# The second attention of a two-layer block: stacked operands and two score products

## The chip, the cores and the metric

The kernel runs on one NeuronCore of a Trainium2 chip. The metric is the device time of one execution in microseconds. Names of engines as the profile has them: PE is TensorE (PEld its weight loads), DVE is VectorE, ACT is ScalarE, POOL is GpSimd, SP is SyncE, which here only issues DMAs.

## What is computed

Two layers, each a cross attention and a mixture-of-experts MLP, over 16 batches of 100 tokens with 512 channels; the context has 361 positions per batch. The first attention is linear, the second is the one that the change is about. It has 16 query heads of 32 channels and 4 groups of keys and values, a mask over positions, and a position bias with a slope per head. Cut to what matters:

```python
q = (x1 @ Wq).reshape(B, 100, 16, 32);  k, v = (ctx @ Wk, ctx @ Wv)   # 4 groups of 32
scores = einsum(q, k[group of head]) / sqrt(32) + slope[h] * (position - token)
scores = where(mask, scores, very negative)
out = softmax(scores, over 361 positions) @ v[group of head]          # 100 x 512
x = x + tanh(gate) * (out @ Wo)
```

## The kernel before

Everything is on one core, and the order of the work is written out by hand for each engine; engines meet at counting semaphores. Matrix products are made in fp16 with a high and a low half of each operand, in three passes (`PASSES`: high by high, high by low, low by high); `product` (L1611 to L1616) is the helper of all 512-deep products, so L1616 stands for many stages. Tokens are in 13 tiles of 128 for the layers, in chunks of 400 (`CW`) for query products and in batches of 100 for attention. PSUM has eight banks of 512 f32 words a partition.

The stage in question follows the last block of the first MLP. In that block's tail (`norm_after`, L1850 on) the residual is added and normalised tile by tile: DVE adds and measures, POOL raises to the power -1/2 (L589), ACT normalises (L737), PE turns (L1629), ACT and DVE make the high and low columns (L742, L1104). After the transposes of tile 9, `first_queries` gives PE the first chunk of query products. The other three chunks follow (`queries1`), and their halves are written by ACT (L955) and DVE (L1551) as a matrix `q1T`, channels on partitions.

Then the batches, in loops of two. ctxT of a batch (722 KB) comes by SP (L568), ACT makes its high half (L960), POOL the low one (L689). `keys1` is one product of 12 matmuls, `values1` three products of 12 each, both to bank 7. ACT (L965) and DVE (L1558) split the keys per group, ACT copies values (L969, L970). POOL copies the queries of a batch per head group to 32 partitions (L696, eight copies), and the mask to rows 64 to 95 (L700); slopes and positions are in rows 32 and 33 (`ALIBI`), so mask and bias enter the score product itself. `heads` then does, for each of 16 heads: `scores` (L1954), three passes of 100 tokens by 361 positions; the maximum by DVE (L1582); the exponent by ACT with that maximum as bias and the sum as a second output (L979); `turn`, three f32 transposes by PE (L1960); a copy by DVE (L1574); `weigh`, three f32 matmuls of 32 columns with the turned weights as the stationary operand (L1969, each in two instructions). Scores of head h+2 are made before head h is turned, in three banks. At the end of a batch DVE divides (L1565, L1568), PE turns the result (L1650) and ACT and DVE write the columns for the output projection (`project_out`, L1653), whose first product ends the stage.

Of the kernel before, what the change touches and what calls it, by code (L numbers as in the profile page):

```python
# [26 lines left out]
P = 128  # L27
# [8 lines left out]
NCH = 4  # L36
# [50 lines left out]
ALIBI, MASKED, NMASK, FAR = HD, 64, 32, 60000.0  # L87
QS = 1.0 / (WS * HD ** 0.5)
K_AT, V_AT = 4, 11
PREFETCH = (3, 6, 9)  # L90
RANKS_AT = 3
NS = 3
LAG = 4
STORED = 3
# [63 lines left out]
def build(nc, a, out, stop=4):  # L158
    with ExitStack() as ctx:
# [54 lines left out]
        nmax = cols[:, 53:53 + NS]  # L214
        den1 = [cols[:, 16:32], cols[:, 56:72]]
# [33 lines left out]
        used[0] = shared_end  # L249
        k1 = [[carve(NG * SK // 2, F16, "p (g s) -> p g s", g=NG) for _ in range(2)] for _ in range(2)]  # L250
        q1 = [[carve(NH * S // 2, F16, "p (h s) -> p h s", h=NH) for _ in range(2)] for _ in range(2)]
        v1 = [carve(3 * P, F32, "p (t c) -> p t c", t=3) for _ in range(2)]
        pr = [carve(3 * P, F32) for _ in range(NS)]
        pT = [carve(3 * S, F32, "p (t s) -> p t s", t=3) for _ in range(2)]
        mask8 = carve(B * SK // 4, U8, "p (b s) -> p b s", rows=slice(MASKED, MASKED + NMASK), b=B)
        q1T = [big[:, h * KC * TP // 2:(h + 1) * KC * TP // 2].bitcast(F16).rearrange("p (m t) -> p m t", m=KC) for h in range(2)]
        mask16 = big[MASKED:MASKED + NMASK, KC * TP:KC * TP + B * SK // 2].bitcast(F16).rearrange("p (b s) -> p b s", b=B)
# [40 lines left out]
        xn_d = nc.dram_tensor("xn_d", (TP, D), F32, kind="Internal").ap()  # L298
        ys_d = nc.dram_tensor("ys_d", (NTILE * SLOTS, D), F32, kind="Internal").ap()
# [45 lines left out]
        mask_loaded, aug_zero, nmax_ready = sem("mask_loaded"), sem("aug_zero"), sem("nmax_ready")  # L345
        q1_ready = sem("q1_ready")
        copied = sem("copied")
        q1T_ready, mask_ready = sem("q1T_ready"), sem("mask_ready")
        exp_done, pT_ready = sem("exp_done"), sem("pT_ready")
# [35 lines left out]
        for b in range(B):  # L385
# [7 lines left out]
            if b + 2 < B:  # L393
                linear("kT", b + 2, K_BANKS)
        SOFTMAX = ([(f"s{h}", h % NS) for h in range(NH)] + [(f"pT{h}", (3, 6)[h % 2]) for h in range(NH)]
                   + [("k", 7), ("v", 7), ("o", 4), ("oT", 5)])
# [5 lines left out]
        Q_BANKS = ((0, 1, 2, 3), (0, 1, 6, 7))  # L402
        for layer in range(2):
# [3 lines left out]
            plan["att", layer] = banks((LINEAR, SOFTMAX)[layer], (1, B)[layer], other=((), (0, 1, 2, 3, 4, 6))[layer])  # L407
# [10 lines left out]
        for layer in range(2):  # L418
            hi["ln", 2 * layer] = hi_done.span(TT)
            hi["q", layer] = hi_done.span((1, NCH)[layer], (NCH * (KC + NPAIR), KC)[layer])  # L420
            hi["kT", layer] = hi_done.span(B, (KC, NG)[layer])
            hi["oT", layer] = att_hi.span(B)
            hi["ln", 2 * layer + 1] = hi_done.span(TT)
# [55 lines left out]
        ZEROED = pr + [v for pair in k1 + q1 for v in pair]  # L479
        N_ZERO = len(ZEROED) + 2  # L480
# [3 lines left out]
        def _(sp):  # L484
# [72 lines left out]
            if stop >= 3:  # L557
                sp.dma_start(ctx_f, a["ctxT"][0]).then_inc(ctx_loaded, 16)
                sp.wait_ge(phase, 5)
                sp.dma_start(mask8, a["mask_b"]).then_inc(mask_loaded, 16)  # L560
                sp.wait_ge(aug_zero, N_ZERO)
                for par in range(2):
                    for h in range(2):
                        sp.dma_start(q1[par][h][ALIBI:ALIBI + 2], a["q_aug"][h]).then_inc(mask_loaded, 16)
                    sp.dma_start(k1[par][0][ALIBI:ALIBI + 2], a["k_aug"]).then_inc(mask_loaded, 16)
                with sp.Fori(1, B) as b:
                    sp.wait_ge(ctx_split, b + B)
                    sp.dma_start(ctx_f, a["ctxT"][b]).then_inc(ctx_loaded, 16)  # L568
# [15 lines left out]
        def _(pool):  # L584
# [84 lines left out]
            if stop >= 3:  # L669
                powers(2)  # L670

                for v in ZEROED:
# [1410 lines left out]
```

## Time and profile before

| what | value |
|---|---|
| median of 3 runs | 2102.76 us (2101.98 to 2106.15) |
| the profiled execution, its own time | 2103.53 us |
| its span, first to last instruction | 2101.5 us |
| granted TensorE clock, mean | 0.971 of 2.4 GHz |
| PE busy | 1920.3 us, 91%, 16171 matmuls |
| PEld busy | 1344.7 us, 64% |
| DVE busy | 1218.4 us, 58% |
| ACT busy | 832.5 us, 40% |
| POOL busy | 449.5 us, 21% |

The busy share of an engine says how much of the span it had an instruction in work, not that it set the end. Matmuls are pipelined and their ends are modelled, so that the distance from the start of one group to the start of the next says more than a printed duration. In the timelines a line is: start, length, engine, line, operation, output<-input, shapes, count, and in brackets the idle time before it and who ended it.

### The profile page before, as it was taken

What the parts mean: (1) busy time and instruction counts of PE and PEld (TensorE: products, weight loads), DVE (VectorE), ACT (ScalarE), POOL (GpSimd) and SP (SyncE); (2) the same over time, 40 slices, a digit from 0 to 9 for tenths busy, and PEclk for the clock granted to TensorE, in tenths of its full rate; (3) what the DMA queues carried; (4) which work ended last, traced back from release to release, by engine and by line L of the source; (5) the groups of instructions that cost most, each with busy time, mean ns of one, the idle gap of its engine ahead of it and who ended that gap; (6) DMA issues with size and microseconds to landing.
All of it is one profiled execution on the core that took longest, in us unless ns stands there. A gap on an engine that the chain in (4) does not pass through costs nothing.

```text
span 2101.5 us, 41682 instructions
## 1 busy us (share of the span) xinstructions
PE 1920.3 (91%) x16171; PEld 1344.7 (64%) x16171; DVE 1218.4 (58%) x2201; ACT 832.5 (40%) x1597; POOL 449.5 (21%) x492
## 2 busy tenths in 40 slices
PE   2989999999999999789978899999999989999987
PEld 1456666664657777545434688888885547777743
DVE  5645555555556666432565477766766566666644
ACT  3422122113336666422223455555553315666620
POOL 0011111103121111100154333333312222111033
PEclk9999999998999999899989999999999999999999
DMA  5010101102236667330030011000002116666534
GB/s 178 1 43 30 43 30 33 41 2 96 101 99 244 249 249 245 134 111 14 21 114 5 29 39 34 28 28 28 28 0 83 58 74 241 246 238 240 178 105 131
DMA packets 52965, 204.60 MB, mean 97 GB/s; under 512 B 10700, under 2 KB 15564, under 8 KB 46712
## 3 DMA queue, kind: packets, MB, share of 16 engines
q1 hardware_dynamic: 28104, 146.31, 19.3%
q0 software_dynamic: 10560, 34.61, 5.8%
q10 hardware_dynamic: 14192, 22.11, 2.8%
q8 instruction: 83, 1.36, 0.3%
q14 instruction: 26, 0.21, 0.0%
HBM read 171.95 MB, written 31.06 MB: 97 GB/s over the span
## 4 chain that ended last, share of the span: by engine, by line
PE 74%; DVE 9%; ACT 9%; issue 4%; DMA 2%; ACTq 1%; POOL 1%; DVEq 0%; POOLq 0%; SPq 0%
PE psum L1616 48%; PE psum L1969 5%; PE psum L1850 5%; PE psum L1954 5%; PE psum L1960 3%; DVE work L1484 3%; ACT work L889 2%; PE psum L1739 2%; ACT big L894 2%; PE psum L1724 2%; DMA big<-ys_d,offset 2%; DVE work L1419 1%; PE psum L1750 1%; ACTq L761 1%; ACT work L979 1%
## 5 line engine op out<-in xcount | busy, mean ns | idle before, releaser
L1616 PE MATMUL psum<-big,work 128*128 128x256 f16 (+1 forms) x2880 | 321.2, 273 | 27.4 <-DVE work L1484 24.1
L1616 PEld LDWEIGHTS psum<-big,work 128*128 128x128 f16 (+1 forms) x2880 | 289.9, 106 | 67.6 <-issue 42.6
L1616 PE MATMUL psum<-nT_hi,work 128*128 128x400 f16 (+1 forms) x1088 | 213.3, 338 | 20.9 <-DVE work L1419 20.0
L979 ACT ACTIVATE work<-psum,cols 100x361 f32<-100x361 f32 x256 | 143.6, 564 | 109.5 <-DVE cols L1582 108.2
L1850 PE MATMUL psum<-work,big 128*128 128x512 f16 (+3 forms) x663 | 155.9, 395 | 32.4 <-DVE x L1467 21.1
L1969 PEld LDWEIGHTS psum<-work 128*100 128x100 f32 (+1 forms) x1536 | 166.5, 168 | 14.2 <-DVE work L1574 5.0
L1582 DVE TENSOR_REDUCE cols<-psum 100x1 f32<-100x361 f32 x256 | 134.1, 528 | 70.3 <-PE psum L1954 63.4
L1616 PEld LDWEIGHTS psum<-nT_hi,work 128*128 128x128 f16 (+1 forms) x1088 | 110.2, 102 | 99.7 <-DVE work L1419 21.0
L1616 PE MATMUL psum<-work,wproj 128*128 128x361 f16 x960 | 159.4, 322 | 11.8 <-issue 5.3
L1969 PE MATMUL psum<-work 128*100 128x32 f32 (+1 forms) x1536 | 166.8, 245 | 1.1 <-DVE work L1574 0.2
L1616 PE MATMUL psum<-wproj,work 128*128 128x512 f16 (+3 forms) x1152 | 163.5, 302 | 2.9 <-DVE work L1558 2.9
L1894 PE MATMUL psum<-work,big 128*128 128x512 f16 (+1 forms) x720 | 162.5, 379 | 1.2 <-DVE big L1497 1.2
L1954 PE MATMUL psum<-work 128*100 128x361 f16 x768 | 161.0, 326 | 0.7 <-ACT work L970 0.6
L1850 PEld LDWEIGHTS psum<-work,big 128*128 128x128 f16 (+3 forms) x663 | 66.6, 102 | 116.9 <-issue 29.6
L1616 PEld LDWEIGHTS psum<-work,wproj 128*128 128x128 f16 x960 | 92.9, 99 | 69.5 <-issue 7.1
L1616 PEld LDWEIGHTS psum<-wproj,work 128*128 128x128 f16 (+1 forms) x1152 | 96.2, 109 | 63.0 <-DVE work L1558 3.4
L1484 DVE SCALAR_TENSOR_TENSOR work<-wproj,work 128x1408 f16<-128x1408 f32 (+1 forms) x60 | 100.0, 1670 | 61.2 <-ACT work L889 61.2
L1574 DVE COPY work<-psum 128x300 f32<-128x300 f32 x256 | 118.8, 464 | 26.6 <-PE psum L1960 18.6
L1484 DVE SCALAR_TENSOR_TENSOR work<-work 128x1408 f16<-128x1408 f32 (+1 forms) x60 | 100.1, 1669 | 57.7 <-ACT work L889 57.4
L1960 PE MATMUL psum<-ident,work 100*128 100x100 f32 x768 | 117.3, 262 | 8.5 <-ACT work L979 7.1
L636 POOL TENSOR_TENSOR work<-work 128x1444 f16<-128x1444 f32 x16 | 46.8, 2928 | 363.8 <-ACT work L800 363.8
L1894 PEld LDWEIGHTS psum<-work,big 128*128 128x128 f16 (+1 forms) x720 | 68.1, 97 | 80.1 <-DVE big L1497 20.4
(187 smaller groups left out, 3030.3 us busy)
## 6 DMA issues: line engine op xcount, KB each, us to landing
wproj<-in_w_expert SPq DMA_DIRECT2D x20, 2176.0 KB, 8.5
work<-in_w_expert SPq DMA_DIRECT2D x20, 2176.0 KB, 8.5
work<-in_ctxT SPq DMA_DIRECT2D x32, 722.0 KB, 4.1
ys_d<-big ACTq DMA_DIRECT2D x40, 512.0 KB, 2.9
xn_d<-norm SPq DMA_DIRECT2D x26, 256.0 KB, 2.0
big<-in_w_attn SPq DMA_DIRECT2D x6, 1024.0 KB, 12.8
work<-in_w_shared SPq DMA_DIRECT2D x2, 2176.0 KB, 8.5
x<-in_x SPq DMA_DIRECT2D x2, 1536.0 KB, 9.1
```

The costliest lines, as they stand in the source:

```text
L636: nc.gpsimd.tensor_tensor(ctx_p[b % 2][1], ctx_f, ctx_p[b % 2][0], ALU.subtract).then_inc(ctx_split, 1)
L889: nc.scalar.activation(wsp[par][0][:, p0:p1], wstage[staged][:, p0:p1], ACT.Copy, scale=WS).then_inc(gw_hi, 1)
L979: nc.scalar.activation(pr[h % NS][0:S, 0:SK], psum[0:S, pl.bank(f"s{h}"), 0:SK], ACT.Exp, bias=nmax[0:S, h % NS:h % NS + 1], accum_out=den ...
L1484: nc.vector.scalar_tensor_tensor(out=wsp[par][1][:, p0:p1], in0=wstage[staged][:, p0:p1], scalar=WS, in1=wsp[par][0][:, p0:p1], op0=ALU.mu ...
L1574: nc.vector.tensor_copy(pT[h % 2], psum[:, pl.bank(f"pT{h}"), 0:3 * S].rearrange("p (t s) -> p t s", t=3)).then_inc(pT_ready, 1)
L1582: nc.vector.reduce_max(nmax[0:S, h % NS:h % NS + 1], psum[0:S, h % NS, 0:SK], AX_X, negate=True).then_inc(nmax_ready, 1)
L1616: ins = nc.tensor.matmul(dst, stationary(sh, k), moving(mh, k), start=n == 0, stop=n == total - 1)
L1850: ins = nc.tensor.matmul(psum[0:tn, 4 + t % 4, :], hT[sh][0:mn, m, t * P:t * P + tn], wsp[par][mh][0:mn, 2 * bn + m * D:2 * bn + (m + 1) * D],
L1894: ins = nc.tensor.matmul(psum[:, 4 + q, :], hg[sh][0:mn, m, q * P:(q + 1) * P], w[mh][0:mn, 2 * GN + m * D:2 * GN + (m + 1) * D], start=n ...
L1954: ins = nc.tensor.matmul(psum[0:S, h % NS, 0:SK], q1[par][sh][:, h, :], k1[par][mh][:, h // 4, :], start=n == 0, stop=n == 2)
L1960: ins = nc.tensor.transpose(psum[:, pl.bank(f"pT{h}"), t * S:(t + 1) * S], pr[h % NS][0:S, t * P:(t + 1) * P], ident[0:S, 0:S])
L1969: ins = nc.tensor.matmul(psum[0:S, 4, h * HD:(h + 1) * HD], pT[h % 2][0:tn, t, :], v1[par][0:tn, t, (h // 4) * HD:(h // 4 + 1) * HD], star ...
```

## The change

The second attention is rewritten; the other stages stay.

- Queries, keys, mask, slopes, positions and the maximum are stacked along the contraction: rows 0 to 31 high by high, 32 to 63 high by low, 64 to 95 low by high, then one mask row, four rows of position terms and two of the maximum, 103 rows (`AUG`). So a score product is one pass instead of three.
- The stack is built by DMA: `queries1` issues 12 DMAs per chunk of 400 tokens from a staging tile to `Q1`, which holds all heads and tokens; `keys1` 12 DMAs per batch from `kst` to one of three `k1`. POOL writes only the mask row.
- Scores are made twice. `largest(b, i)`: for a pair of heads, tokens on partitions, one pass each into banks 5 and 6; DVE takes the negated maximum of both in one instruction. `bounded` limits it, `maxima` turns it by PE into bank 7, ACT and DVE split it into halves and SP sends them by two DMAs to the two maximum rows of `Q1`. `scores(b, g)`: for a group of four heads, positions on partitions, three matmuls of 128 positions by 400 columns into banks 0 to 2; ACT takes one exponent over the three banks, which already is the transposed matrix that `weigh` needs.
- `weigh` has 33 columns per head, the last one of ones, so that the sum of a row comes out of the product (banks 3 and 4).
- The maxima of batch b+1 are made between the groups of batch b. Keys and values are made two batches ahead, the context is loaded to one buffer and split into two pairs of halves. The loops over batches are unrolled.
- `first_queries` now makes keys and values of batch 0, whose context is loaded and split in the block before (`context1(0)` at unit 7 by ACT, `context1` after powers 0 and 4 by POOL, `context1(1)` by ACT at step 5).

The core of the diff, first the order by PE:

```diff
-                    scores(0)
-                    scores(1)
-                    for h in range(NH):
-                        if h + 2 < NH:
-                            scores(h + 2)
-                        if h >= 2:
-                            weigh(h - 2)
-                        turn(h)
...
+                def largest(b, i):
+                    n = b * NPAIR + i
...
+                        pe.wait_ge(m_read, n)
...
+                    for r in range(2):
+                        h = 2 * i + r
+                        ins = nc.tensor.matmul(psum[0:S, 5 + r, 0:SK], Q1[0:AUG, h, b * S:(b + 1) * S], k1[b % 3][0:AUG, h // 4, 0:SK],
...
+                def scores(b, g):
...
+                        pe.wait_ge(exp_done, n)
+                    if g == 0:
+                        pe.wait_ge(m_loaded[b % 2], 32 * (b // 2 + 1))
+                    for t in range(3):
+                        ins = nc.tensor.matmul(psum[:, t, 0:4 * S], k1[b % 3][0:AUG, g, t * P:(t + 1) * P], Q1[0:AUG, 4 * g:4 * g + 4, b * S:(b + 1) * S],
...
+                queries1(0)
+                keys1(1)
+                values1(1)
+                queries1(1)
+                for c in range(2, NCH):
+                    queries1(c, lambda m: largest(0, (c - 2) * KC + m))
+                maxima(0)
+                largest(1, 0)
+                largest(1, 1)
+                for b in range(B):
+                    after, later = b + 1 < B, b + 2 < B
+                    scores(b, 0)
+                    if after:
+                        largest(b + 1, 2)
+                    if b:
+                        weigh(b - 1, 3)
...
+                        largest(b + 1, 3)
...
+                        keys1(b + 2)
...
+                        largest(b + 1, 4)
+                    scores(b, 1)
...
+                        largest(b + 1, 5)
+                    weigh(b, 0)
...
+                        largest(b + 1, 6)
+                    if b:
+                        turn(b - 1)
...
+                        largest(b + 1, 7)
+                    scores(b, 2)
+                    weigh(b, 1)
...
+                        maxima(b + 1)
...
+                        values1(b + 2)
+                    scores(b, 3)
...
+                        largest(b + 2, 0)
+                    weigh(b, 2)
...
+                        largest(b + 2, 1)
+                weigh(B - 1, 3)
+                turn(B - 1)
```

`values1(b)` for b of 2 and more goes to bank 7 and waits for `m_low` of batch b-1, the end of the reading of the turned maxima. DVE, in its order:

```diff
+                for b in range(B):
+                    if b + 1 < B:
+                        largest(b + 1, 2)
+                    if b:
+                        quotient1(b - 1, 1)
...
+                        largest(b + 1, 3)
+                        largest(b + 1, 4)
...
+                        keys1(b + 2)
...
+                        for i in range(5, NPAIR):
+                            largest(b + 1, i)
+                        bounded(b + 1)
+                    if b:
+                        columns1(b - 1)
+                    quotient1(b, 0)
...
+                        maxima(b + 1)
...
+                        largest(b + 2, 0)
+                        largest(b + 2, 1)
```

ACT and SP:

```diff
+                columns_hi(2, lambda j: context1(1) if j == 5 else None)
+                keys1(0)
+                values1(0)
+                queries1(0)
+                keys1(1)
+                values1(1)
+                context1(2)
+                for c in range(1, NCH):
+                    queries1(c)
+                maxima(0)
+                for b in range(B):
+                    exponents(b, 0)
...
+                        context1(b + 3)
...
+                        keys1(b + 2)
+                    exponents(b, 1)
+                    if b:
+                        columns1(b - 1)
+                    exponents(b, 2)
...
+                        maxima(b + 1)
...
+                        values1(b + 2)
+                    exponents(b, 3)
...
+                def queries1(c):
+                    sp.wait_ge(q1_low, KC * (c + 1))
+                    for r in range(4):
+                        for to, h in ((KHI, 0), (KLO, 0), (KHI2, 1)):
+                            sp.dma_start(Q1[to:to + HD, :, c * CW:(c + 1) * CW].rearrange("p (m r) t -> p m r t", r=4)[:, :, r, :],
+                                         qst[c % 2][h][HD * r:HD * (r + 1)]).then_inc(q1_loaded[c % 2], 16)
...
+                queries1(0)
+                keys1(1)
+                context1(2)
+                queries1(1)
...
+                queries1(2)
...
+                context1(3)
+                queries1(3)
+                maxima(0)
+                for b in range(B):
+                    if b + 2 < B:
+                        keys1(b + 2)
+                    context1(b + 4)
+                    if b + 1 < B:
+                        maxima(b + 1)
```

## Rows read from the trace of the kernel before

**Rows 1.** Chain that ended last, in order of time: start, length, what.

```profile
1124.32 8.12 PE psum L1616 x48
...
1200.17 2.03 PE psum L1616 x36
...
1215.05 1.87 PE psum L1616 x12
...
1559.46 2.01 PE psum L1616 x36
...
1591.40 15.97 PE psum L1616 x60
```

**Rows 2.** Stretches: length, busy PE, PEld, DVE, ACT, POOL, clock, DMA share, GB/s.

```profile
1101.00:1124.30 23.30, 20.78 (x113) 11.31 (x112) 18.52 (x42) 10.91 (x18) 3.48 (x5) 1.00 0.00 1
1124.16:1181.53 57.37, 43.88 (x254) 25.87 (x251) 16.45 (x32) 15.88 (x31) 28.30 (x25) 0.88 0.05 17
1181.53:1591.40 409.87, 398.05 (x3856) 355.49 (x3857) 284.92 (x620) 222.52 (x634) 126.27 (x150) 0.98 0.08 26
1283.39:1308.77 25.38, 24.73 (x245) 22.11 (x245) 17.84 (x39) 13.99 (x40) 8.42 (x11) 1.00 0.09 29
```

**Rows 3.** Timeline of PE within the first batch.

```profile
1186.76 0.45 PE L1960 MATMUL psum<-ident,work 100*128 100x100 f32 x3
1187.05 0.63 PE L1954 MATMUL psum<-work 128*100 128x361 f16 x3
1187.52 0.64 PE L1969 MATMUL psum<-work 128*100 128x32 f32 x6
1187.99 0.46 PE L1960 MATMUL psum<-ident,work 100*128 100x100 f32 x3
```

**Rows 4.** Groups of one batch (1285 to 1310.64): busy, mean ns, idle before.

```profile
L979 ACT ACTIVATE work<-psum,cols 100x361 f32<-100x361 f32 x16 | 9.0, 564 | 6.5 <-DVE cols L1582 6.4
...
L1582 DVE TENSOR_REDUCE cols<-psum 100x1 f32<-100x361 f32 x17 | 8.9, 528 | 5.7 <-PE psum L1954 5.1 <-ACT work L979 0.4
...
L689 POOL TENSOR_TENSOR work<-work 128x1444 f16<-128x1444 f32 x1 | 2.9, 2927 | 15.3 <-ACT work L960 15.3
...
L960 ACT ACTIVATE work<-work 128x1444 f16<-128x1444 f32 x1 | 1.4, 1416 | 0.0
...
L1568 DVE TENSOR_TENSOR norm<-psum,cols 100x512 f32<-100x512 f32 x1 | 0.7, 693 | 0.1
...
L813 ACT ACTIVATE nT_hi<-psum 128x400 f32 x1 | 0.5, 493 | 0.0
```

**Rows 5.** Timeline of all engines, first exponent to first transpose.

```profile
1184.55 0.19 ACT L979 ACTIVATION_READ_ACCUMULATOR work<-psum,cols 100x1 f32 x1
...
1184.79 0.29 PEld L1960 LDWEIGHTS psum<-ident,work 100*128 100x128 f32 x3 [2.02 <-ACT work L979]
```

**Rows 6.** Timelines of POOL, ACT and PE in the preparation.

```profile
1121.96 0.69 POOL L589 TENSOR_TENSOR rstd<-rstd,mhalf 128x2 f32<-128x2 f32 x1 [4.82 <-DVE rstd L1090]
...
1122.25 1.06 ACT L742 ACTIVATE nT_hi<-psum 128x512 f16<-128x512 f32 x2
...
1125.68 1.52 ACT L737 ACTIVATE norm<-x,nmr,rstd 128x512 f32<-128x512 f32 x2 [2.37 <-DVE nmr L1097]
...
1170.55 3.66 PE L1616 MATMUL psum<-work,wproj 128*128 128x361 f16 x12 [4.98 <-POOL work L689]
```

**Rows 7.** Timelines: DMA issues by SP, and POOL behind the last of them.

```profile
889.41 5.09 SPq L510 DMA_DIRECT2D work<-in_w_shared  x4
...
1142.58 0.25 SPq L565 DMA_DIRECT2D work<-in_k_aug  x1
...
1144.18 5.00 POOL L681 TENSOR_SCALAR big<-work 32x5776 f16<-32x5776 uint8 x1 [3.14 <-DMA work<-in_k_aug]
```

**Rows 8.** DMA issues: KB each, median us from issue to landing.

```profile
work<-in_ctxT SPq DMA_DIRECT2D x32, 722.0 KB, 4.1
...
work<-in_w_shared SPq DMA_DIRECT2D x9, 256.0 KB, 6.4
```

More of the change, by code:

```diff
@@ new lines, in keys1, with maxima @@
+                def keys1(b):
+                    if b >= 3:
+                        sp.wait_ge(s_full, (b - 2) * NG)
+                    sp.wait_ge(k_low, b + 1)
+                    for g in range(NG):
+                        for to, h in ((KHI, 0), (KLO, 1), (KHI2, 0)):
+                            sp.dma_start(k1[b % 3][to:to + HD, g, 0:SK], kst[b % 2][h][HD * g:HD * (g + 1)]).then_inc(k_loaded[b % 2], 16)
+                def maxima(b):
+                    sp.wait_ge(m_low, b + 1)
+                    for h in range(2):
+                        sp.dma_start(Q1[AT_MAX + h:AT_MAX + h + 1, :, b * S:(b + 1) * S], mrow[b % 2][h]).then_inc(m_loaded[b % 2], 16)
@@ L1003, in _, with maxima @@
-                att_columns(pl, B - 1)
+                        if c >= 2 and m == 0:
+                            act.wait_ge(q1_loaded[c % 2], 16 * 12 * (c // 2))
+                        nc.scalar.activation(qst[c % 2][0][:, m, :], psum[:, pl.bank(f"q{m}"), 0:CW], ACT.Copy, scale=QS).then_inc(hi_done.sem, 1)
+                def maxima(b):
+                    act.wait_ge(mT_full, b + 1)
+                    if b >= 2:
+                        act.wait_ge(m_loaded[b % 2], 32 * (b // 2))
+                    nc.scalar.activation(mrow[b % 2][0], psum[0:NH, 7, 0:S], ACT.Copy).then_inc(m_hi, 1)
@@ L1594, in _, with keys1 @@
[L1594 to L1601 removed]
+                def keys1(b):
+                    dve.wait_ge(k_hi, b + 1)
+                    nc.vector.scalar_tensor_tensor(out=kst[b % 2][1], in0=psum[:, (5, 5, 7)[min(b, 2)], 0:SK], scalar=1.0 / WS,
+                                                   in1=kst[b % 2][0], op0=ALU.mult, op1=ALU.subtract).then_inc(k_low, 1)
@@ L1988, in heads, with turn @@
-                    weigh(NH - 2)
-                    weigh(NH - 1)
-                keys1(0)
-                values1(0)
-                heads(0, 0, False, True)
-                with pe.Fori(0, B // 2 - 1) as j:
-                    heads(j * 2 + 1, 1, True, True)
-                    heads(j * 2 + 2, 0, True, True)
-                heads(B - 1, 1, True, False)
-                att_transposes(1, pl, B - 1)
+                    ins.then_inc(pv_full, 1)
+                def turn(b):
+                    pe.wait_ge(norm_ready.sem, norms["att", 1].at(b))
+                    pe.wait_ge(k_low, min(b + 3, B))
+                    for k in range(KC):
+                        ins = nc.tensor.transpose(psum[:, 7, k * S:(k + 1) * S], norm[b % 2][0:S, k * P:(k + 1) * P], ident[0:S, 0:S])
+                    ins.then_inc(oT_full, 1)
```

472 lines of the change are left out of this document (265 added, 207 removed).

## The prediction

> **What bounds the kernel now.** I read the chain that ended last first: most of it is TensorE work, and the second attention stands in it as lines L1969, L1954 and L1960 beside L1616. So I followed that chain, and TensorE, in order of time. The stage that the change touches runs from the first query product after the last block of the first MLP (1124.16 us) to the first output projection (1591.40), 467.2 us [rows 1, 2]. The table of stretches shows how it divides: 57.4 us of preparation (1124.16 to 1181.53) in which TensorE is busy 43.9, then 409.9 us of heads in which it is busy 398.1, at a granted clock of 0.98 [rows 2]. The batches repeat: the value products of the next batch start at 1200.17 in the first batch and at 1559.46 in the fifteenth, 14 periods in 359.3 us, 25.66 us each [rows 1]. In one such period VectorE is busy 17.8, ScalarE 14.0 and GpSimd 8.4 of 25.4 us, TensorE 24.7 [rows 2]. So the loop is bound by TensorE's own stream; the time follows what that stream holds, as long as no other chain takes its place.
>
> **What a head costs now.** In the undisturbed stream one head is three f32 transposes, a start-to-start slot of 0.29 us (1186.76 to 1187.05); three f16 passes of scores, 0.47 (to 1187.52); six weight-load and matmul pairs for the values, 0.47 (to 1187.99) [rows 3]. The printed durations are longer, since matmuls overlap; slots add up, durations don't. 16 x (0.47 + 0.47 + 0.29) = 19.7, keys 1.87, values 2.03 [rows 1], four output transposes 0.4: 24.0. The rest up to 25.66 is the turn of the loop and waits.
>
> **The loop after the change, TensorE's slots per batch.** Scores for the maximum: 16 single passes of 0.47 / 3 = 0.155, 2.5 us. Scores turned: 12 matmuls with 400 moving columns; 48 such took 8.12 us, 0.169 each [rows 1], 2.0 us. The three transposes per head go (4.7 us) because the second product already has positions on partitions. Values: 96 matmuls of the same stationary shape, 7.5 us; the column of ones makes 33 moving columns of 32. That is unshown; bounds 0 (the weight loads set the pace) and 1/32 of 7.5 = 0.2 us. I take 0, the slot of the same stationary shape, and leave 3 us for the whole loop to the range. Keys 1.87, values 2.03, output transposes 0.4, the turned maxima 0.1. Sum 16.4 us.
>
> **Its waits.** I wrote one steady batch out from the engines' orders in the diff, zero at scores(b, 0). Hops: the last matmul ends 0.16 after its slot, an engine follows 0.05 later (ScalarE done at 1184.74, transpose 1184.79 [rows 5]); I allow 0.05 to 0.15. A maximum over two banks reads 722 elements: 361 take 0.53 and a multiplication of 512 takes 0.69 [rows 4], about 1.06 ns an element, so 0.53 + 0.38 = 0.91 us. Banks 5 and 6 are one buffer, so pair n+1 waits for that read; a pair needs some 1.2 us, and where only a 0.5 us group stands between two pairs TensorE stops: pairs 1 to 2 (0.7), 4 to 5 (0.7, VectorE is late by the quotient), 6 to 7 with only the output transposes between (0.8). The others have 1.9 us of values or keys between and cost nothing; without that cover each would cost 0.8. Last, values1(b+2) writes bank 7, where the turned maxima lie, and waits for m_low: transposes end, ScalarE copies 0.25, VectorE has quotient1(b, 0) first (reciprocal 0.2, half of the 0.69 multiplication [rows 4], hops), then 0.2: 1.2 us. Everything of TensorE queues behind it. Stalls 3.4, so a period of **19.8 us**.
>
> Who is late next? VectorE: 8 x 0.91 = 7.3 for maxima, keys 0.53 (one instruction for four), quotient 1.2, columns 0.56, small ones 0.4: 10 us. ScalarE: an exponent over three banks is not in the trace. Lower bound by the slope of the copies (0.49 for 400 elements, 1.42 for 1444, 0.89 ns each [rows 4]) from 0.56 at 361: 1.3 us; upper in proportion, 1.87. I take 1.3, as the 0.56 has a fixed part; four 5.2 us, context 1.4, keys 0.5, values 0.7, rest 0.8: 8.6. Even 1.87 is just ready for the next scores. GpSimd keeps 2.93 for the context [rows 4] and a mask copy of as many elements as now, and sheds its eight query copies, so it stays below its 8.4. SP: twelve key DMAs, context, two maxima. Small issues take 0.25 us [rows 7], 0.27 allowed: keys from 7.5 (k_low) to 10.9, context 11.3, landing 4.1 later [rows 8] at 15.4; maxima leave at 14.7. The last of the small DMAs was issued at 1142.58 and GpSimd, waiting for it, began at 1144.18 [rows 7]: 1.6 us. So maxima arrive near 17.3 and scores(b+1, 0) comes at 19.8: 2.5 us to spare. Bounds for that landing are 1.6 and the 6.4 of the 256 KB DMAs behind larger ones [rows 8]; the maxima are 3 KB, so I stay at the low end, and the high end (+2.3 a batch) goes into the range. The pieces are 200 bytes. The Trainium skill (DMA: Bandwidth & Descriptors, Specifications) says that below 512 bytes a transfer does a read-modify-write; no row prices it, and the slack would take a landing half as long again.
>
> **The preparation.** The first query chunk (8.1 us) in the tail gives way to keys and values of batch 0 (3.9 us), whose context is prefetched: ScalarE's copy of 1.4 us stands in the last block, where it waits for TensorE most of the time, and costs nothing. GpSimd's second context subtraction (2.93) stands ahead of power(2, 5): ScalarE makes its half at 1122.8 to 1124.2 (after the first column copy of 1122.25), GpSimd ends at 1127.1, and the power of 1121.96 comes at 1127.2 [rows 6]; the scale it feeds was used at 1125.68, so the tail's last tiles come 2.5 us later. But TensorE is then no longer in an 8 us chunk when tile 10 is due: 10 and 11 are turned near 1130, tile 12 by 1132.6 (some 3 us sooner than now), and phase 6 releases SP near 1134. TensorE: queries(0) 1132.6 to 1141.7, keys and values of batch 1 to 1145.6, queries(1) to 1153.7. SP meanwhile: 12 keys, 21 constants (four of 256 pieces, 0.45 each; the rest 0.27), 12 queries at 0.35, 12 keys, then context 2: issued at 1153, there at 1157.3. ScalarE's in-order stream has context1(2) ahead of the copies of queries(1), so these start at 1158.7 and their banks come free at 1160: TensorE idles 6.3 us, where it used to idle 5.0 for a context [rows 6] later on. That restart is slow: twelve matmuls took 3.66 [rows 6] instead of 1.87, +1.8, here and again below. Then eight products and eight maxima pairs, 18.7 us and the ramp, to 1182. The last low halves at 1183, 12 DMAs (4.2), the maxima's two (0.6) behind them in SP's queue, landing 2: scores(0, 0) at **1190**, with +2 for the clock after this second gap. So the preparation becomes 68 us from 57.4.
>
> **Sum.** 68 + 14 x 19.8 (batches 0 to 13) - 1.9 (no values of a batch before the first) + 14.0 (batch 14: no keys, no values, no wait for bank 7, two pairs fewer) + 14.7 (batch 15: scores 2.0, values of five groups 9.4, output 0.5, waits for exponents, quotient and columns about 2.8) = 372.0 us, against 467.2: -95.2. The profiled span 2101.5 becomes 2006.3; the profiled run's own time was 2.0 more than its span (2103.5) and the median 0.8 below that: **2007.5 us**.
>
> **Rivals.**
> (1) The DMA queue becomes the bound, the case that ends **slower**. Speaking for it: four issues behind a large one took 5.09 us in the first MLP, 1.27 each [rows 7]. Then SP holds keys until 7.5 + 12 x 1.1 = 20.7, context's 4.1 us of transfer goes ahead of the maxima, and scores(b+1, 0) starts at 27: loop 378, preparation some 90, ends 29: 497, +30, **2132 us**. At 1 us per DMA it is level with before, below 0.5 it costs nothing. Against it: those carried 64 to 256 KB each, keys 23 KB.
> (2) TensorE's clock falls in the loop. It would be busy 16.4 of 19.8 us, 83%, in pieces with gaps of 0.7 to 1.2 us. Speaking against: from 1101 to 1124.3 it was busy 20.8 of 23.3 us (89%), with its waits between the groups, and the granted clock was 1.00 [rows 2]. The product after the 5 us gap took 3.66 instead of 1.87, as at the 1.2 GHz level [rows 1, 6]. With half of the loop so, a batch is 26.4 us and the stage 468: **2104**, no change; with all, slower. The Trainium skill (TensorE: Matmul & The Clock Gate, A second HAM failure mode: psum-queue depth-cycling) describes just such micro-idles between bank groups as enough to make the clock swing; the row bears this out only at 89%.
> (3) The exchange is a few us late in each batch as with the 6.4 us landing above, or with ScalarE's exponents at 1.87 and copies queued behind them: +2.3 to 3 a batch, 14 times, with the preparation's DMAs at twice the assumed 0.35 a few us more: **2045**, 2035 to 2065.
>
> **Chances.** Forecast (1985 to 2035) 0.72; rival 3, 0.13; rival 1, 0.08; rival 2, 0.05 (0.02 of it level); better than 1985 0.02. Forecast and rival 3 up to 2060 make the range 1985 to 2060. A run tells 0.2%, 4 us, from no change; faster 0.87, within 0.02, slower 0.11.
>
> **What would show it.** The value products of successive batches 19.8 us apart; pair 2, 5 and 7 and the value product as the places where TensorE waits, each on VectorE; no wait for m_loaded; exponents of 1.3 us; maxima of 0.9; first scores near 1190 with one idle of about 6 us behind ScalarE's context and one of 6 behind the query DMAs. Key DMA issues of over 0.5 us, or a granted clock under 0.95 in the loop, would make it wrong.

## The result, and the profile after

The changed kernel takes 2122.38 us, the kernel before 2102.77, measured side by side: a ratio of 1.0082, 95% interval 1.0066 to 1.0098. The forecast was 2007.5, with 0.11 left for slower. Ratios and intervals leave out an execution in a slower state; experiments 11 and 12 had one each, which their medians include. The profiled execution after took 2122.48 us, its span is 2120.7, and the mean granted clock of TensorE fell from 0.971 to 0.926.

The time is lost where the change was made. The first query product of before stood at 1124.16; the first output projection starts at 1611.44, in before at 1591.40 [rows 1]. That is 20.0 us later, about what the whole kernel lost (19.6). Yet TensorE's work did get less: 1881.0 us busy after 1920.3.

Stretches of the changed kernel: length, busy time of each engine, granted clock, DMA share, GB/s. The first two are preparation and heads, to be read against the second and third of [rows 2]; the last two lie in the fifteenth and sixteenth batch.

```profile
1127.25:1220.84 93.59, 50.79 (x324) 29.67 (x322) 30.47 (x43) 17.21 (x33) 14.67 (x15) 0.79 0.42 81
1220.84:1611.44 390.60, 351.57 (x2715) 290.41 (x2716) 146.51 (x242) 123.49 (x150) 57.53 (x27) 0.78 0.12 34
1560.00:1580.00 20.00, 18.09 (x100) 14.40 (x99) 8.25 (x14) 4.53 (x5) 0.00 (x0) 0.58 0.00 1
1580.00:1600.00 20.00, 20.00 (x112) 18.36 (x112) 1.56 (x6) 5.55 (x5) 0.00 (x0) 0.50 0.01 1
```

Counted as the forecast counted (preparation from 1124.16), the preparation took 96.7 us where I had 68, and the heads 390.6 where I had 304.0 (372.0 - 68): 28.7 + 86.6 = 115.3 us, the whole miss (2122.4 - 2007.5 = 114.9).

**The preparation.** Timeline of SP's DMA issues, the queue that builds the stacks, and below it the timeline of ScalarE and TensorE behind it (start, length, engine, line, what; in brackets the idle time and who ended it).

```profile
1138.41 7.59 SPq L595 DMA_DIRECT2D work<-wproj  x12
1146.05 2.57 SPq L609 DMA_DIRECT2D big<-in_q_aug  x4
...
1150.18 5.60 SPq L617 DMA_DIRECT2D work<-in_k_aug  x4
...
1159.83 2.45 SPq L617 DMA_DIRECT2D work<-in_k_aug  x4
1162.33 0.68 SPq L618 DMA_DIRECT2D work<-work  x1
1163.05 7.81 SPq L586 DMA_DIRECT2D big<-work  x12
1170.91 7.57 SPq L595 DMA_DIRECT2D work<-wproj  x12
1178.52 0.58 SPq L580 DMA_DIRECT2D work<-in_ctxT  x1
```

```profile
1182.95 1.41 ACT L891 ACTIVATE work<-work 128x1444 f16<-128x1444 f32 x1 [32.52 <-DMA work<-in_ctxT]
1185.51 1.49 PE L1724 MATMUL psum<-nT_hi,wproj 128*128 128x400 f16 x4 [27.54 <-DVE work L1637]
...
1195.06 0.51 PE L2080 MATMUL psum<-work,big 103*100 103x361 f16 x2 [2.33 <-DVE work L1644]
...
1211.68 0.25 PE L2093 MATMUL psum<-ident,work 100*16 100x100 f32 x1 [2.04 <-DVE work L1648]
...
1220.84 1.16 PE L2107 MATMUL psum<-big,work 103*128 103x400 f16 x3 [6.95 <-DMA big<-big]
```

Most issues cost SP 0.61 to 0.65 us: twelve key DMAs 7.59, twelve query DMAs 7.81, four with broadcast constants 2.57. The first four of the keys' constants took 5.60, 1.4 each. In all 57 issues stand ahead of the context of batch 2 and hold it until 1178.52. ScalarE, in order, has the copy of that context ahead of the copies of queries(1), so the banks stay taken, and TensorE idles 27.5 us where I had 6.3.

**The loop.** First the chain that ended last, in order of time: the value products, once a batch. Between the second and the last line lie twelve batches: (1552.76 - 1266.02) / 12 = 23.9 us each, forecast 19.8, before 25.66 [rows 1].

```profile
1240.64 4.02 PE psum L1724 x36
1266.02 3.83 PE psum L1724 x36
1289.68 3.76 PE psum L1724 x36
...
1552.76 3.83 PE psum L1724 x36
```

TensorE's waits between 1240 and 1560 (line, releaser, us in total, times, longest):

```profile
PE psum L2080 <- DVE work L1644: 21.4, 39, 0.7
PE psum L1724 <- DVE big L1652: 11.2, 14, 0.8
```

Groups of the batch from 1289.68 to 1313.32 (busy, mean ns of one, idle before), against [rows 4]:

```profile
L1644 DVE TENSOR_REDUCE work<-psum 100x2 f32<-100x722 f32 x8 | 7.3, 909 | 11.6 <-PE psum L2080 11.6
L1053 ACT ACTIVATE work<-psum,work 128x1200 f32<-128x1200 f32 x4 | 5.0, 1262 | 3.5 <-PE psum L2107 3.5
```

These are the waits that were forecast, at the places forecast and no longer than forecast, and the two durations fit (0.91 and 1.3 us). What didn't fit is the speed of the matmuls themselves. Timeline of TensorE, the same 24 value products early in the loop and at its end:

```profile
1245.85 2.23 PE L2125 MATMUL psum<-wproj,work 128*100 128x33 f32 x24
1247.91 0.49 PE L2080 MATMUL psum<-work,big 103*100 103x361 f16 x2
...
1580.11 4.09 PE L2125 MATMUL psum<-wproj,work 128*100 128x33 f32 x24
```

Four heads take 2.06 us from start to start in the first (1245.85 to 1247.91), and the second prints 4.09 us where the first prints 2.23, at a granted clock of 0.50, the 1.2 GHz level. In the steady loop the low level falls elsewhere: the f32 products of the heads mostly run at full speed, and the f16 products that make keys and values from the context stand almost wholly at the low level, with the clock back at full as they end. Those 12 key products print 3.52 us where the same 12 at full speed print 2.03 (at 1127.25), the 36 value products 3.3 to 3.8 where before had 2.03 [rows 1]. Together that is some 3 us a batch. The f32 value products of four heads, and the key products behind them:

```profile
1298.04 2.23 PE L2125 MATMUL psum<-wproj,work 128*100 128x33 f32 x24
...
1300.59 3.52 PE L1724 MATMUL psum<-work,wproj 128*128 128x361 f16 x12
```

After the last of these f16 groups the clock falls once more at about 1563 and stays at 0.50 to the end of the heads. Over 300 us of the loop it is 0.84; in before it was 0.98. Stretch of the changed kernel, and the same one of before (PE alone):

```profile
1240.00:1540.00 300.00, 269.42 (x2230) 0.84 0.14 42
```

```profile
1240.00:1540.00 300.00, 293.97 (x2861) 0.98 0.08 27
```

### The profile page after: what moved, and what is told of

Same layout as the page of the kernel before. It is cut to its first block, busy times and chain, and to the rows that moved or that the text cites. A ratio compares the mean times of both kernels' runs of the same rounds, so it can differ in the third digit from the quotient of the medians.

```text
span 2120.7 us, 37130 instructions
## 1 busy us (share of the span) xinstructions
PE 1881.0 (89%) x15099; PEld 1283.9 (61%) x15099; DVE 1095.2 (52%) x1834; ACT 737.0 (35%) x1117; POOL 368.1 (17%) x359
## 3 DMA queue, kind: packets, MB, share of 16 engines
q1 hardware_dynamic: 46658, 156.16, 21.5%
## 4 chain that ended last, share of the span: by engine, by line
PE 71%; DVE 12%; ACT 7%; issue 3%; DMA 2%; SPq 2%; ACTq 1%; POOL 1%; DVEq 0%; POOLq 0%
PE psum L1724 47%; PE psum L2125 7%; PE psum L1958 5%; DVE work L1566 3%; PE psum L2080 3%; ACT work L955 2%; PE psum L1847 2%; DVE work L1644 2%; ACT big L960 2%; DMA big<-ys_d,offset 2%; PE psum L1832 2%; PE psum L2107 1%; DVE work L1501 1%; PE psum L1858 1%; ACTq L819 1%
## 5 line engine op out<-in xcount | busy, mean ns | idle before, releaser
L1644 DVE TENSOR_REDUCE work<-psum 100x2 f32<-100x722 f32 x128 | 116.3, 909 | 175.4 <-PE psum L2080 174.5
L1724 PE MATMUL psum<-wproj,work 128*128 128x512 f16 (+3 forms) x1152 | 182.6, 332 | 11.2 <-DVE big L1652 11.2
L1724 PE MATMUL psum<-work,wproj 128*128 128x361 f16 x960 | 172.6, 339 | 7.1 <-issue 5.3
L2125 PEld LDWEIGHTS psum<-wproj,work 128*100 128x100 f32 (+1 forms) x1536 | 171.1, 192 | 4.6 <-issue 2.0
L2125 PE MATMUL psum<-wproj,work 128*100 128x33 f32 (+1 forms) x1536 | 167.4, 271 | 0.0
L1724 PEld LDWEIGHTS psum<-wproj,work 128*128 128x128 f16 (+1 forms) x1152 | 113.7, 130 | 74.1 <-DVE big L1652 14.3
L1724 PE MATMUL psum<-nT_lo,work 128*128 128x400 f16 (+1 forms) x544 | 117.1, 339 | 0.0
L1053 ACT ACTIVATE work<-psum,work 128x1200 f32<-128x1200 f32 x64 | 80.7, 1261 | 86.6 <-PE psum L2107 86.6
L704 POOL TENSOR_TENSOR work<-work 128x1444 f16<-128x1444 f32 x16 | 46.8, 2927 | 364.0 <-ACT work L858 364.0
L740 POOL TENSOR_TENSOR work<-work 128x1444 f16<-128x1444 f32 x16 | 46.7, 2919 | 325.1 <-ACT work L891 325.1
L667 POOL COPY offset<-source 128x2 uint32 (+1 forms) x40 | 14.9, 373 | 486.5 <-PE psum L1977 380.4
```

Of the source, the lines that this page charges most:

```text
L704: nc.gpsimd.tensor_tensor(ctx_p[b % 2][1], ctx_f, ctx_p[b % 2][0], ALU.subtract).then_inc(ctx_split, 1)
L740: nc.gpsimd.tensor_tensor(ctx_p[b % 2][1], ctx_f, ctx_p[b % 2][0], ALU.subtract).then_inc(ctx_split, 1)
L1053: nc.scalar.activation(PT[g % 2].rearrange("p t j s -> p t (j s)"), psum[:, 0:3, 0:4 * S], ACT.Exp, scale=anym[:, b:b + 1]).then_inc(exp_d ...
L1644: nc.vector.reduce_max(negm[b % 2][0:S, 2 * i:2 * i + 2], psum[0:S, 5:7, 0:SK], AX_X, negate=True).then_inc(m_read, 1)
L1724: ins = nc.tensor.matmul(dst, stationary(sh, k), moving(mh, k), start=n == 0, stop=n == total - 1)
L2125: ins = nc.tensor.matmul(psum[0:S, 3 + g // 2, (h % 8) * VW:(h % 8 + 1) * VW], PT[g % 2][0:tn, t, j, :], v1[b % 3][0:tn, t, g, :], start=t ...
```

## The experiments

Two theories had to be told apart for each half: is the preparation's loss the price of the issues on SP, or of the chain behind them; is the loop's loss the waits between pairs of heads (G, gaps) or the composition of the stream, from which the dense f16 passes were taken (W, work)? The comparisons give the median time, and its ratio to before with the interval. Behind experiment 12 stands the stretch 1240 to 1540 of six of the kernels.

**1. Context of batch 2 sent ahead of the wait for the phase.**

```diff
                 context1(1)
+                context1(2)
                 sp.wait_ge(phase, 6)
 ...
                 keys1(1)
-                context1(2)
                 queries1(1)
```

> The changed kernel with one DMA moved: SP issues the context of batch 2 before it waits for phase 6, instead of behind the first keys, the constants, the first queries and the second keys. Theory 1 (the preparation is bound by SP's issue time, 0.63 us for each of its DMAs): ScalarE no longer waits until 1183 and TensorE's gap of 27.5 us goes, but the stack of the first chunk is still complete only near 1173 and some 90 DMAs of 0.63 us stand between 1138 and the last maxima, so scores(0, 0) come near 1203 instead of 1220.8: about 2104 us. Theory 2 (it was only this one late context): scores(0, 0) near 1193, about 2094 us.

2109.09 us, 1.0026 (1.0013 to 1.004). TensorE's waits in the preparation of this kernel:

```profile
1173.48 0.81 PE L2080 MATMUL psum<-work,big 103*100 103x361 f16 x2 [12.60 <-DMA big<-work]
...
1209.10 1.16 PE L2107 MATMUL psum<-big,work 103*128 103x400 f16 x3 [6.97 <-DMA big<-big]
```

The first scores come 11.7 us sooner (1220.84 to 1209.10), the kernel gains 13.3. The 27.5 us wait is gone; instead TensorE waits 12.6 us for the query DMAs, behind the same queue. That is theory 1, with the first scores 6 us later than it had them.

**2. In addition the 21 constant DMAs issued from GpSimd.** `nc.gpsimd.dma_start` for `sp.dma_start` in these, behind a wait for phase 6.

> As x1_context_first, and the 21 constant DMAs are issued by GpSimd, idle at that time, instead of SP. Theory 1: SP's queue loses another 17 us (1146.0 to 1163.0), scores(0, 0) near 1190: about 2092 us. If another chain sets the preparation (ScalarE's and VectorE's halves, TensorE's products), the same as x1 within 4 us.

2094.98 us, 0.9961 (0.9947 to 0.9975), a little faster than before. First scores at 1197.3. Stall and issues there:

```profile
1166.38 0.81 PE L2082 MATMUL psum<-work,big 103*100 103x361 f16 x2 [4.65 <-DMA big<-work]
```

```profile
1140.15 11.33 SPq L595 DMA_DIRECT2D work<-wproj  x12
1151.52 7.80 SPq L586 DMA_DIRECT2D big<-work  x12
```

Theory 1 again: 23.5 of the 28.7 us of the preparation were SP's queue, and with it 27.4 us of the time went. But the saving is smaller than the 21 issues: SP's own twelve key DMAs took 11.33 us beside GpSimd's (7.59 without them).

**3. Each score pass for the maximum made three times.**

```diff
-                    for r in range(2):
+                    for r in (0, 1) * 3:
```

> The changed kernel with every score product for the maximum issued three times into the same bank with the same result, so that the stream holds as many f16 score passes as before and the same waits. 16 x 2 x 0.155 = 5.0 us more TensorE work per batch, 80 us in all, at the 2.4 GHz level. Theory W (the clock is granted by which work is in the stream; what was taken out kept it up): granted clock in the loop near 1.00 instead of 0.83, period 20.3 + 5.0 = 25.3 instead of 23.9 us, in all about +20: 2140 us. Theory G (the gaps of 0.5 to 0.8 us lower it): clock stays near 0.83, period about 30, in all +90: 2210 us.

2155.43 us, 1.0242 (1.0223 to 1.0261). 32 more passes a batch of 0.155 us are 5.0 us, 79 in sixteen batches; the kernel lost only 33, since the clock rose from 0.84 to 0.94. W had 1.00 and 2140, G 0.83 and 2210: the result is on W's side. The number of waits hardly changed (19.7 us in 36 for 21.4 in 39), so the added work did it.

**4. The maximum read from every eighth column** (`psum[0:S, 5:7, 0:SK:8]`). DVE's read gets shorter (253 ns for 909), and with it the waits.

> The changed kernel with the maximum taken over every eighth position only (the softmax doesn't depend on which finite value is subtracted, as long as nothing overflows). VectorE's read takes some 0.25 instead of 0.91 us, so TensorE's waits before pairs 1, 5 and 7 (29 us in all) go; the 0.8 us wait for bank 7 stays. Theory G: the clock rises to 1.00, period 18.5 to 19 us, about 2045 us. Theory W: the clock stays at 0.83 or lower, only the waits go: about 2095 us.

2081.77 us, 0.9896 (0.9878 to 0.9913). The clock rose to 0.87 only; the time lies between W's 2095 and G's 2045. Waits of TensorE from 1220 to 1560:

```profile
PE psum L2107 <- DMA big<-big: 17.8, 11, 8.3
PE psum L1724 <- DVE big L1652: 11.6, 14, 0.8
PE psum L2080 <- issue: 3.1, 8, 0.6
PE psum L2080 <- DVE work L1644: 1.4, 3, 0.7
```

The pairs no longer wait (1.4 us). In their place comes the DMA of the maxima, of which the changed kernel had none in the loop: 8.3 us are its first wait, the other ten together 9.5.

**5. The kernel before, with one of its three score passes.** None of the change is in it, and the output misses the two small products.

```diff
-                        for n, (sh, mh) in enumerate(PASSES):
+                        for n, (sh, mh) in enumerate(PASSES[:1]):
```

> The kernel before, with its scores made in the first of the three passes only (high by high; the low halves are left out of the scores, so the output is coarser). Nothing else changes: transposes, copies, waits, DMAs and preparation stay. TensorE loses 2 x 0.155 x 16 = 5.0 us a batch. Theory W (the passes taken out kept the clock up): the granted clock in the loop falls clearly below 0.98, to 0.85 or 0.9, and the period is 22 to 23 us instead of 20.7: 2050 to 2060 us. Theory G (only gaps lower the clock; this loop has almost none): clock stays 0.98, period 20.7, about 2024 us.

2182.52 us, 1.0376 (1.0354 to 1.0397): 5 us of TensorE's work per batch less, and 80 us more. It is the largest miss of the study: neither theory had a slower kernel. The clock fell as W had it and further (0.77), but this run doesn't keep the two theories apart, since the shorter scores also opened waits. From 1240 to 1540:

```profile
PE psum L1960 <- ACT work L979: 18.1, 20, 1.1
PE psum L1969 <- DVE work L1574: 13.1, 37, 0.4
```

Together 31.2 us of 300, where the kernel before has 4.2. So in a batch, which takes 30.5 us here, some 3 are waits and, at 0.77, about 7 the clock (0.23 x 30.5).

**6. Value columns 32 for 33.** One channel of each head is left out.

> The changed kernel with 32 moving columns in the value product instead of 33: channel 0 of each head is left out, the column of ones stays. In the changed kernel a group of 24 pairs takes 2.07 us at the 2.4 GHz level, where before 4 heads of 32 columns took 1.88. If the 33rd column is the cause: 4 x 0.19 us a batch at full clock, some 14 us in all: about 2108 us. If it is the operands' layout or the missing variety beside it: no change, 2122.

2122.92 us, 1.0086 (1.0066 to 1.0106): no difference from the changed kernel. The group of 24 products prints the same length at the full level as with 33 columns:

```profile
1260.35 2.23 PE L2125 MATMUL psum<-wproj,work 128*100 128x32 f32 x24
```

The column of ones is free, as forecast. Why four heads take 2.06 instead of 1.88 us (4 x 0.47, [rows 3]) was not found.

**7. Experiments 3 and 4 together.**

> The maxima's products three times and the maximum over every eighth position: the passes are back and the waits before pairs 1, 5 and 7 are gone. Against x3_maxima_tripled (2155 us, granted clock 0.94 to 0.97 in the loop) the waits take 29 us away. If gaps have a part in the clock, it is 1.00 now and the period 25 or less: 2115 us. If they have none, the clock stays where it was in x3 and only the waits go: 2126.

2117.29 us, 1.0064 (1.0047 to 1.008). With 32 more passes a batch it is 5 us faster than the changed kernel, at a clock of 0.97. Without the pair waits the clock rose by another 0.03, so the waits have a part in it.

**8. Experiment 2, with the maxima of batch 0 ahead of `queries1(3)` on SP, and `values1(b + 2)` behind `largest(b + 2, 0)`.**

> x2_constants_by_pool (2095 us), and in addition: SP sends the maxima of batch 0 before the last chunk's query DMAs (needed only from batch 12 on), and TensorE makes the values of b+2 after the last scores and one pair instead of directly after the turned maxima (ScalarE copies them after the last exponent). The first takes 12 x 0.63 = 7 us out of the preparation, the second hides the wait of 0.8 us in 14 batches, 11 us. Both full: 2077 us. If ScalarE's later copy or the last exponent then comes late, or the clock falls further, 2085 to 2095.

2111.7 us, 1.0046 (1.002 to 1.0072), missed. First scores at 1190 as expected, but a new wait in nine batches, up to 2.6 us. From 1200 to 1560:

```profile
PE psum L2082 <- DVE work L1646: 23.1, 42, 1.3
PE psum L2082 <- issue: 17.2, 9, 2.6
```

**9. The same without the move of `values1`.**

> The constants from GpSimd and context 2 early, as before (2095.0 us), and only one more edit: on the SP queue the maxima of the first batch go ahead of queries1(3); values1(b+2) stays where the changed kernel has it. It takes apart the run in which both that order and a later values1 were made together (2111.7 us). Theory A, that the late values1 was what cost there (it put a wait for k_loaded ahead of largest(b+2,0) in 9 batches): scores(0,0) at 1190, no such waits in the loop, 2088 us. Theory B, that the earlier start of the loop costs by itself, in granted clock: scores(0,0) at 1190, and a time of 2095 or more with a clock under 0.82 in the loop's windows.

2090.22 us, 0.993 (0.9912 to 0.9948). The waits on "issue" are gone, so they came from the move: `largest(b + 2, 0)` needs the key DMAs, and the values were their cover. Theory A as to the waits. They explain only part of the 21.5 us between the two medians: the profiled execution of experiment 8 was its fastest (2096.77), 5 us above the profiled one here, and no trace shows its slower ones. The queue's new order brings 4.8 us against experiment 2, at the edge of both intervals, though the first scores come 9.7 sooner (1187.6 for 1197.3). From the second batch's first scores to the fifteenth's it takes 316.6 us at a clock of 0.82, where experiment 2 took 311.4 at 0.84: half of the gain is given back there, as B had it.

**10. The kernel before with two of its three passes** (`PASSES[:2]`, `stop=n == 1`).

> The kernel before with the scores of the second attention in two of their three f16 passes (the third, a product of the query's second half with the key's first, is left out). It takes some 2.5 us of TensorE's work from each batch of 25.66 us; with one pass the same kernel had taken 2182.5 us against 2102.8 at a granted clock of 0.77 in the loop, instead of 0.98. Theory W, that the granted clock follows how much of the stream is made of the dense f16 passes: the clock lies between, 0.80 to 0.93, and the time is above 2110 us (with half of the loss, 2140). Theory G, that the one-pass kernel lost its clock to waits that its short scores opened (PE waited there for ScalarE in every pair): with two passes the waits are mostly filled, the clock stays at 0.96 or more and the time is 2070 to 2095 us.

2104.41 us, 1.0013 (0.9995 to 1.0032): 2.5 us a batch less work, some 40 in all, and no gain. The clock (0.90) lies between those of three and of one pass, as W had it; the time fell short of W's 2110, and is above G's 2070 to 2095. Here too the waits grew, to 15.6 us from 1240 to 1540 (4.2 in before, 31.2 in experiment 5), so that work and waits changed together.

**11. Experiments 2 and 4 together.**

> The changed kernel with the two edits that each lowered its time: context of batch 2 sent ahead of the wait for the phase and the 21 constant DMAs issued from GpSimd (2095.0 us, against 2122.4), and the maximum taken over every eighth key column (2081.8 us). What is left out: the maximum is that of one column in eight, which shifts the exponents by another number for each row. Theory that the preparation and the loop lose independently: the gains add, 2122.4 - 27.4 - 40.6 = 2054 us, scores(0,0) at 1197 us and a loop period of 22.9 us. Rival, that what is won ahead of the loop is given back to it in granted clock (the loop starts after less idle time of TensorE): the sum falls short by 10 us or more, 2065 to 2080, with scores(0,0) at 1197 all the same and a clock below 0.84 in the loop. Under 2060 the first holds.

2051.55 us, 0.9736 (0.9714 to 0.9759), 2.6% faster than before and, with experiment 12, the best of all: the gains add (2054 expected). The maximum of one column in eight is only safe as a shift where no score lies so far above it that the exponent overflows; the quotient doesn't depend on the shift.

**12. Experiments 9 and 4 together.**

> The three edits together: constants from GpSimd with context 2 early, the maxima of the first batch ahead of queries1(3), the maximum over every eighth key column (the maximum of the other columns is left out, as above). If the gains add: 2088 - 40.6 = 2047 us. If what the preparation gains is lost in granted clock: no better than the kernel without the second edit, 2054 to 2070 us.

2052.04 us, 0.9699 (0.9644 to 0.9754); its interval overlaps that of the last, so no gain from the order on SP is shown. The traces show where it went. The first scores come at 1186.75 instead of 1197.26, but from the second batch's first scores to the fifteenth's the loop takes 10 us more, at a lower clock; experiment 11, then experiment 12:

```profile
1219.12:1497.70 278.58, 256.22 (x2301) 212.36 (x2302) 59.26 (x207) 103.58 (x129) 53.23 (x25) 0.90 0.15 44
1209.48:1498.41 288.93, 267.06 (x2303) 219.13 (x2301) 59.37 (x208) 103.58 (x129) 53.22 (x25) 0.86 0.14 42
```

That is the second theory of the expectation, the gain lost in granted clock, at a time just below its 2054. Why the same loop gets another clock when it starts earlier isn't shown.

The stretch 1240 to 1540 of six kernels; length, PE busy, granted clock, DMA share, GB/s. Experiment 3:

```profile
1240.00:1540.00 300.00, 271.65 (x2333) 0.94 0.13 39
```

Experiment 4:

```profile
1240.00:1540.00 300.00, 276.26 (x2385) 0.87 0.14 41
```

Experiment 7 (3 and 4):

```profile
1240.00:1540.00 300.00, 289.20 (x2638) 0.97 0.14 43
```

Experiment 5 (before, one pass) and experiment 10 (before, two):

```profile
1240.00:1540.00 300.00, 268.30 (x2080) 0.77 0.07 25
```

```profile
1240.00:1540.00 300.00, 284.61 (x2561) 0.90 0.09 29
```

Experiment 11 (2 and 4), whose heads end near 1530, so that the stretch holds some of the next stage:

```profile
1240.00:1540.00 300.00, 275.50 (x2409) 0.88 0.13 39
```

Reading them in pairs: passes added at about the same idle time (experiment 3 against the changed kernel, 28 us idle against 31), clock 0.84 to 0.94. Waits taken away at the same passes (experiment 4 against the changed kernel, 24 us idle): 0.84 to 0.87. Passes taken from the old kernel: 0.98, 0.90, 0.77, but with idle times of 6, 15 and 32 us, so these three alone wouldn't decide. The work moves the clock more than the waits do, but the waits have a part (experiment 7 against 3: 11 us idle against 28, 0.94 to 0.97). And one stretch has no waits at all: from 1580 to 1600 the changed kernel's TensorE is busy 20.00 of 20 us, most of it in f32 value products, at 0.50. The clock had fallen before it, where waits of up to 1.1 us stand; but from 1574 to 1609 no wait is printed, and the clock doesn't come back.

## Why the prediction was wrong

**"SP: small issues take 0.25 us, 0.27 allowed."** The failed term of the preparation. It measured 0.61 to 0.65 for most of the key, query and constant DMAs, and 1.4 for four. From the end of the wait for the phase to the issue of context 2 I had 1134 to 1153; it was 1138.41 to 1178.52, so 40 us instead of 19, for the same 57 issues. I took the one small issue of [rows 7]; the kernel before has five more like it, 0.25 to 0.29 each, but none with the new kernel's shapes. The other issue row of the group gave 1.27 each, and I set it aside because its DMAs are large. Experiments 1 and 2 confirm the queue as the cause of 23.5 us. What makes these issues dearer than those isn't shown. The first rival had the right mechanism and, with some 90 us, nearly the right preparation (96.7); its delay of every batch didn't come, at 0.63 instead of 1.1 us an issue.

**The one idle of 6.3 us behind ScalarE's context.** Right chain (TensorE, behind ScalarE's copies, behind its context, behind SP), wrong length: 27.5, by the term above.

**The tail.** I priced GpSimd's second context subtraction and not its first. Timeline of GpSimd after the change, then the second power of before:

```profile
1098.29 2.91 POOL L740 TENSOR_TENSOR work<-work 128x1444 f16<-128x1444 f32 x1
...
1108.49 0.69 POOL L657 TENSOR_TENSOR rstd<-rstd,mhalf 128x2 f32<-128x2 f32 x1 [5.40 <-DVE rstd L1172]
...
1127.29 2.93 POOL L740 TENSOR_TENSOR work<-work 128x1444 f16<-128x1444 f32 x1 [7.06 <-ACT work L891]
1130.18 0.69 POOL L657 TENSOR_TENSOR rstd<-rstd,mhalf 128x2 f32<-128x2 f32 x1
```

```profile
1105.40 0.69 POOL L589 TENSOR_TENSOR rstd<-rstd,mhalf 128x2 f32<-128x2 f32 x1 [3.65 <-DVE rstd L1090]
```

The power that stood at 1105.40 comes at 1108.49, and the first projection of the stage with it, 1127.25 for 1124.16: 3.1 us. The second subtraction delays its power to 1130.18, the same 3 us after the forecast 1127.2. SP starts at 1138.41, not 1134.

**"TensorE's clock falls in the loop", chance 0.05.** This rival came true; it is the failed step of the loop. Against it I had set one row, a stretch at 89% busy with clock 1.00 [rows 2]. The changed loop is just as busy, 269.4 of 300 us, and gets 0.84. Busy share was the wrong thing to compare: the work inside the stretch differs. The rival's price was also too high per batch (26.4 us with half of it at the lower level; 23.9 was seen), and its reason, short idles, is the smaller part. The Trainium skill (TensorE: Matmul & The Clock Gate, A second HAM failure mode: psum-queue depth-cycling) describes a kernel whose micro-idles between bank groups make the clock swing. Here taking nearly all of the pair waits away gave 0.03 of clock, and the stretch without any wait had 0.50, so the measurement puts the work first.

**What it costs.** The stream at the full level, with the slots as measured: 19.8 + 16 x (2.06 / 4 - 0.47) = 20.5 us. So the wider slot is 0.7 a batch, and the clock 23.9 - 20.5 = 3.4; the slow key and value products above show some 3 of it directly. Experiment 7 agrees: its 192 scores spread over 370.5 us (1223.4 to 1593.9), 23.5 a batch; without the 5.0 of added passes 18.5, and with the pair waits of the changed kernel back (21.4 us in 13.4 batches, 1.6 each) 20.1, the last two batches being lighter than the rest. Over 14 batches the loop lost 4.1 x 14 = 57 us; the other 29 of the 86.6 lie in the first batch (value products 4.02 us instead of 2.03) and in the last two (clock 0.58 and 0.50), which I had at full speed.

**"The maxima arrive with 2.5 us to spare."** True as it stood: no wait for them in the loop after the first. But only because the period was 23.9. SP needs 7.6 us for the keys instead of 3.3, the maxima land 3.1 us after their issue (median) instead of 1.6, and where the loop is shorter (experiments 4 and 11: the 192 scores in 343 and 330 us, against 379) the wait is there, 9.5 us in ten batches of experiment 4. At the forecast period of 19.8 it would have been a part of the third rival.

**What held.** The places and sizes of the waits (pairs 0.5 to 0.7, bank 7 0.8 where I had 1.2), the exponent over three banks, the maximum over two, the free 33rd column, GpSimd and ScalarE off the critical path, the first scores' wait of about 6 us behind the query DMAs (6.95). TensorE's work went down as counted but for the wider value slot; what it was worth did not.

**Open.** Which property of the f16 passes keeps the clock up isn't settled. It isn't only the score passes: in the steady loop the clock also came back as the f16 key and value products ended. All that was added or taken was f16 score passes; f32 products were never added to a stream at full clock. Nor is one number for the composition shown to order the kernels of both layouts. The cause of the 0.04 us wider slot per head is open too, and why experiment 8's times spread from 2096.8 to 2127.3.

## What to carry to other kernels

Before taking dense passes out of a TensorE-bound loop, look at what is left in the stream: if it is mostly narrow f32 products, part or all of the gain can be paid back in granted clock, and leaving one pass out of the unchanged kernel warns of it for the price of a one-line edit, if its new waits are read beside the clock. Count the DMAs that an edit puts on one queue, bound the price of an issue by the dearest in the trace as well as by the cheapest, and ask who stands behind the last of them. Then shorten the waits that remain, since they were worth 2% here.

## What the runs showed that was not expected

- Less work can be slower: 5 us a batch taken from TensorE's 25.66 made the old kernel 80 us slower (2182.52), at a granted clock of 0.77 in place of 0.98 and with 31 us of waits in 300 in place of 4. A third of its scores left out instead was level (2104.41, 0.90).
- TensorE without a gap, 20.00 us busy of 20, mostly in narrow f32 products, at the 1.2 GHz level.
- Dense f16 products can be the ones that pay for a low clock: in the steady loop the f32 products mostly ran at full speed, and the f16 key products after them took 3.52 us instead of 2.03.
- Issues of small DMAs on SP don't have one price: 7.59 us for twelve key DMAs of 23 KB and 7.81 for twelve query DMAs of 100 KB, but 5.60 for four of 2.8 KB, 0.57 for two in the kernel before, and 11.33 for twelve key DMAs while GpSimd issues its own beside them.
